# A selective-scan layer with feed-forward on one core: sums over the states moved from SBUF to PSUM, chunks by halves of the channels

## The chip, the cores and the metric

One core of a Trainium2 chip runs one program. The metric is the device time in microseconds of one execution. TensorE (PE in the profile, PEld its weight loads), VectorE (DVE), ScalarE (ACT), GpSimd (POOL) and SyncE (SP, which issues the DMAs) each work through a queue of their own in order and meet at semaphores.

## The reference

Input `x` is 4 x 1024 tokens of 256 numbers, all float32. A Mamba layer with 512 inner channels and 16 states, a residual with layer norm, then a feed-forward of width 1024 with ReLU, again with residual and layer norm:

```python
xz = x @ in_proj_w.T;  xc, z = split(xz)            # 512 channels each
u = silu(causal_conv4(xc) + conv_b)
dt_low, Bp, Cp = split(u @ x_proj_w.T, [16, 32])     # 16 + 16 + 16 columns
delta = softplus(dt_low @ dt_proj_w.T + 2 * dt_proj_b)
state[d, n] = exp(delta[d] * A[d, n]) * state[d, n] + delta[d] * Bp[n] * u[d]   # over the tokens
y[d] = sum_n state[d, n] * Cp[n] + u[d] * D[d]
x1 = layernorm(x + (y * silu(z)) @ out_proj_w.T)
out = layernorm(x1 + relu(x1 @ w1 + b1) @ w2 + b2)
```

## The kernel before

The tokens go in eight units of 512 (two per sequence; the second starts from the first's final states). Channels lie on the partitions in four tiles (KT = 4). A unit `s` has 64 slots `q`: state `n = q // 4`, channel tile `k = q % 4`. Every engine runs through the same units and slots in program order, and beside the scan of unit `s` it does, at slots written out by hand in tables (`X_PE`, `DT_ACT`, `Z_DVE` and so on), the preparation of unit `s + 1` (projection, convolution, u, softplus, rows of B) and the gating, output projection, layer norm and feed-forward of unit `s - 1` in two pairs of 256 tokens (`due_prep`, `due_gate`, `due_post`). A task of a late engine holds up all that stands behind it in that queue.

One slot of the scan runs through five engines:
- SP loads one row of B per state, broadcast to 128 partitions (`load_b`, ring of four).
- GpSimd multiplies `dbu = du * B` (L428; L423 in the last unit), ring of four.
- ScalarE writes `dA = exp(delta * A)` to PSUM (L489, L484), ring of two.
- VectorE scans `h = dA * h + dbu` along the 512 tokens (L675; the last unit in halves of 256, L666), into SBUF.
- When all four tiles of a state are there, TensorE transposes h so that tokens lie on the partitions (L790), 4 x 4 transposes of 128x128 per state, and VectorE adds `acc += hT * C` with C as a number per partition (L622). For the states 1, 4, 8 and 11 (`SHARED`) ScalarE multiplies by C (L500) and GpSimd adds (L436).

```python
666/675  nc.vector.tensor_tensor_scan(h[:, state_no % H_RING, k, :], dA[i % 2][:, :], dbu[:, i % DB_RING, :], ...)
790      nc.tensor.transpose(hT[t % 2][:, c * P:(c + 1) * P], h[:, (NS * g + m) % H_RING, c, t * P:(t + 1) * P], ident[:])
622      nc.vector.scalar_tensor_tensor(out=acc[:, g % 2, t, :], in0=hT[t % 2][:, :], scalar=ct[:, g % 2, t, n:n + 1],
                                        in1=acc[:, g % 2, t, :], op0=ALU.mult, op1=ALU.add)
436      nc.gpsimd.tensor_tensor(acc[:, g % 2, t, :], acc[:, g % 2, t, :], prod[:, (i - 1) % T_RING, :], ALU.add)
```

acc starts as `u * D`, made by TensorE with a diagonal (L869) and copied by ScalarE (L571). The finished sums are transposed back (L882) and multiplied with the gate in one 128x1024 step per pair (L755). The final state of a unit is copied on VectorE (L684, L690). Of the convolution, three channel tiles are taps on VectorE (L704) and one is four matmuls with diagonals made by GpSimd (L402, L813). Softplus is `max(dt, 0) + ln(1 + exp(-|dt|))` with a correction of the rounding of `1 + t`: ScalarE L556 to L558, VectorE L725, L729, then one Ln over all four tiles on ScalarE (L565) and VectorE L737. `du = delta * u` is on GpSimd (L441), in the first unit on VectorE (L742). Layer norm's power of -0.5 is on GpSimd (L445, L448). The residual of the second norm is added on VectorE (L765). All of TensorE's other matmuls are recorded at L773.

## Time and profile before

| | |
|---|---|
| three runs | 1253.17, 1253.57, 1254.41 us (median 1253.57) |
| profiled execution | 1255.7 us, span of the trace 1253.9 us |
| VectorE busy | 1175.1 us, 94% of the span |
| TensorE, GpSimd, ScalarE busy | 972.5, 874.4, 721.9 us |
| granted TensorE clock, mean | 0.88 |
| DMA | 55.43 MB, mean 44 GB/s |

An engine's busy time is the union of its instructions' spans; a matmul's end is modelled, so TensorE's busy time is no measure of its peak. The time of an instruction runs from its start to the end of its writes, and the next one on the same engine starts a little before that. "Idle before" is time in which the engine waited ahead of the instructions of a group, and the name behind the arrow is the work that released it.

### The profile page before, as it was taken

What the parts mean: (1) busy time and instruction counts of PE and PEld (TensorE: products, weight loads), DVE (VectorE), ACT (ScalarE), POOL (GpSimd) and SP (SyncE); (2) the same over time, 40 slices, a digit from 0 to 9 for tenths busy, and PEclk for the clock granted to TensorE, in tenths of its full rate; (3) what the DMA queues carried; (4) which work ended last, traced back from release to release, by engine and by line L of the source; (5) the groups of instructions that cost most, each with busy time, mean ns of one, the idle gap of its engine ahead of it and who ended that gap; (6) DMA issues with size and microseconds to landing.
All of it is one profiled execution on the core that took longest, in us unless ns stands there. A gap on an engine that the chain in (4) does not pass through costs nothing.

```text
span 1253.9 us, 15210 instructions
## 1 busy us (share of the span) xinstructions
PE 972.5 (78%) x4512; PEld 698.2 (56%) x4512; DVE 1175.1 (94%) x1527; ACT 721.9 (58%) x1269; POOL 874.4 (70%) x695
## 2 busy tenths in 40 slices
PE   6468666797878878797778878688777977877887
PEld 2334454466645656465654666455554656656665
DVE  3899999999999999999999999999999999999971
ACT  4655735566557664567555665566645675454532
POOL 1478886877778696787967877786867879665520
PEclk9776678887989898898998979899998989979989
DMA  5111111111111110112101121111101112111000
GB/s 169 39 49 45 50 34 36 33 44 59 34 51 44 34 51 34 51 44 60 34 25 51 44 59 34 51 36 43 51 26 35 51 35 59 34 51 32 28 10 17
DMA packets 40485, 55.43 MB, mean 44 GB/s; under 512 B 5186, under 2 KB 23107, under 8 KB 40404
## 3 DMA queue, kind: packets, MB, share of 16 engines
q1 hardware_dynamic: 40404, 54.46, 14.6%
q8 instruction: 37, 0.61, 0.2%
q14 instruction: 44, 0.36, 0.1%
HBM read 49.99 MB, written 4.46 MB: 43 GB/s over the span
## 4 chain that ended last, share of the span: by engine, by line
DVE 44%; PE 24%; issue 18%; POOL 11%; ACT 1%; DVEq 1%; DMA 0%; SPq 0%; POOLq 0%; ACTq 0%
DVE h L675 16%; DVE acc L622 11%; PE po L773 11%; POOL dbu L428 8%; PE hT L790 7%; PE pp L773 6%; DVE h L666 4%; DVE cv L704 3%; POOL acc L436 3%; DVE sp_w L725 2%; DVE delta L737 1%; DVE zg L748 1%; DVE stats L628 1%; DVE stats L629 1%; DVE state L684 1%
## 5 line engine op out<-in xcount | busy, mean ns | idle before, releaser
L428 POOL TENSOR_TENSOR dbu<-du,bbc 128x512 f32<-128x512 f32 x448 | 580.2, 1309 | 211.9 <-DVE h L675 176.7
L790 PE MATMUL hT<-ident,h 128*128 128x128 f32 x2048 | 341.3, 300 | 212.7 <-DVE acc L622 158.2
L489 ACT ACTIVATE dA<-delta,A 128x512 f32<-128x512 f32 x448 | 308.3, 690 | 330.6 <-DVE h L675 329.7
L790 PEld LDWEIGHTS hT<-ident,h 128*128 128x128 f32 x2048 | 255.2, 154 | 324.4 <-DVE h L675 205.2
L675 DVE TENSOR_TENSOR_SCAN h<-dA,dbu 128x512 f32<-128x512 f32 x256 | 307.1, 1207 | 0.7 <-ACT dA L489 0.7
L622 DVE SCALAR_TENSOR_TENSOR acc<-hT,ct,acc 128x512 f32<-128x512 f32 x400 | 290.4, 726 | 14.7 <-PE hT L790 14.4
L675 DVE TENSOR_TENSOR_SCAN h<-dA,state,dbu 128x512 f32<-128x512 f32 x192 | 241.6, 1269 | 0.0
L436 POOL TENSOR_TENSOR acc<-acc,prod 128x512 f32<-128x512 f32 x112 | 164.1, 1465 | 0.0
L773 PE MATMUL po<-x1T,w 128*128 128x256 f32 x448 | 121.8, 421 | 1.5 <-ACT x1T L591 1.4
L423 POOL TENSOR_TENSOR dbu<-du,bbc 128x512 f32<-128x512 f32 x64 | 81.0, 1275 | 41.4 <-DVE h L666 41.2
L773 PE MATMUL po<-w,hid 128*128 128x256 f32 x448 | 109.1, 387 | 0.1
L773 PEld LDWEIGHTS po<-x1T,w 128*128 128x128 f32 x448 | 90.7, 213 | 20.0 <-ACT hid L597 5.0
L773 PEld LDWEIGHTS po<-w,hid 128*128 128x128 f32 x448 | 82.0, 192 | 25.7 <-issue 14.9
L773 PE MATMUL pp<-xTz,winT 128*128 128x256 f32 x256 | 81.6, 475 | 17.5 <-DVE delta L729 9.0
L484 ACT ACTIVATE dA<-delta,A 128x256 f32<-128x256 f32 x128 | 55.9, 469 | 62.4 <-DVE h L666 61.1
L666 DVE TENSOR_TENSOR_SCAN h<-dA,state,dbu 128x256 f32<-128x256 f32 x128 | 88.4, 731 | 0.0
L500 ACT ACTIVATE prod<-hT,ct 128x512 f32<-128x512 f32 x112 | 75.4, 674 | 17.5 <-PE hT L790 12.8
L773 PEld LDWEIGHTS pp<-xTz,winT 128*128 128x128 f32 x256 | 58.7, 241 | 31.5 <-issue 20.0
L445 POOL TENSOR_TENSOR rs<-rs,mhalf 128x2 f32<-128x2 f32 x16 | 11.2, 699 | 92.6 <-DVE rs L633 92.6
L704 DVE SCALAR_TENSOR_TENSOR cv<-xs,convw,cv 128x512 f32<-128x512 f32 x63 | 73.6, 1168 | 1.5
L773 PE MATMUL pp<-xT,winT 128*128 128x512 f32 x120 | 69.5, 712 | 6.9 <-DMA convb<-in_conv_b 6.9
L773 PE MATMUL po<-woT,zg 128*128 128x256 f32 x208 | 62.8, 456 | 4.3 <-DVE zg L755 4.2
(130 smaller groups left out, 1129.5 us busy)
## 6 DMA issues: line engine op xcount, KB each, us to landing
bbc<-b_rows SPq DMA_DIRECT2D x128, 256.0 KB, 3.2
xT<-in_xT SPq DMA_DIRECT2D x8, 512.0 KB, 3.8
xTz<-in_xT SPq DMA_DIRECT2D x16, 256.0 KB, 3.6
xrT<-in_xT SPq DMA_DIRECT2D x16, 256.0 KB, 4.3
out<-y SPq DMA_DIRECT2D x16, 256.0 KB, 2.2
w<-in_w SPq DMA_DIRECT2D x2, 1024.0 KB
winT<-in_winT SPq DMA_DIRECT2D x2, 512.0 KB, 4.9
woT<-in_woT SPq DMA_DIRECT2D x1, 512.0 KB
```

The source lines that it names most:

```text
L423: nc.gpsimd.tensor_tensor(dbu[:, i % DB_RING, :].rearrange("p (a l) -> p a l", a=2), du[:, s % 2, c:c + 2, half * HL:(half + 1) * HL], b_r ...
L428: nc.gpsimd.tensor_tensor(dbu[:, i % DB_RING, :], du[:, s % 2, k, :], bbc[:, t % B_RING, :], ALU.mult).then_inc(s_db, 1)
L436: nc.gpsimd.tensor_tensor(acc[:, g % 2, t, :], acc[:, g % 2, t, :], prod[:, (i - 1) % T_RING, :], ALU.add).then_inc(s_shared, 1)
L484: step = nc.scalar.activation(dA[i % 2][:, b * HL:(b + 1) * HL], delta[:, s % 2, c + b, half * HL:(half + 1) * HL], ACT.Exp, scale=A[:, c ...
L489: nc.scalar.activation(dA[i % 2][:, :], delta[:, s % 2, k, :], ACT.Exp, scale=A[:, k, n:n + 1]).then_inc(s_da, 1)
L500: nc.scalar.activation(prod[:, (i - 1) % T_RING, :], hT[t % 2][:, :], ACT.Copy, scale=ct[:, g % 2, t, m:m + 1]).then_inc(s_prod, 1)
L622: nc.vector.scalar_tensor_tensor(out=acc[:, g % 2, t, :], in0=hT[t % 2][:, :], scalar=ct[:, g % 2, t, n:n + 1], in1=acc[:, g % 2, t, :], o ...
L666: step = nc.vector.tensor_tensor_scan(h[:, state_no % H_RING, c + b, at:at + HL], dA[i % 2][:, b * HL:(b + 1) * HL], dbu[:, i % DB_RING, b ...
L675: nc.vector.tensor_tensor_scan(h[:, state_no % H_RING, k, :], dA[i % 2][:, :], dbu[:, i % DB_RING, :], 0.0 if first else state[:, KT * n + ...
L704: tap = (nc.vector.scalar_tensor_tensor(out=conv(v, c), in0=xs[:, c, HALO - j:HALO - j + L], scalar=convw[:, c, HALO - j:TAPS - j], in1=co ...
L773: return nc.tensor.matmul(out, lhsT, rhs, start=start, stop=stop)
L790: last = nc.tensor.transpose(hT[t % 2][:, c * P:(c + 1) * P], h[:, (NS * g + m) % H_RING, c, t * P:(t + 1) * P], ident[:])
```

## The change

The scan still runs over eight units, 64 slots each, but a unit now goes by halves of the channels: step `t` (32 per unit) is one half (two tiles) and one state, and the states of the first half all pass before the second half's. (The last unit goes by halves of its tokens instead, with all four tiles.) The sum over the states is no longer taken with tokens on the partitions. Instead the products `h * C` are formed with C as a row broadcast to 128 partitions, and TensorE adds them by transposing matmuls that accumulate in PSUM (`y`, two banks). It starts with `u * D` from ScalarE.

- For the seven states 0, 2, ..., 12 (`POOL_STATES`) the scan writes h to SBUF and GpSimd multiplies two tiles at once (gg). For the other nine the scan writes its result in place over dA in PSUM, and VectorE multiplies (gd).
- dbu is made for two tiles in one GpSimd instruction. dA has three slots instead of two; a slot of the nine states is free only after gd.
- SP loads a row of B and a row of C for each of the 32 steps.
- ScalarE copies y to SBUF at the end of a half, TensorE transposes it back into `pb`, VectorE multiplies with the gate, 128x512 at a time.
- All four convolution tiles are diagonal matmuls on TensorE, u reads PSUM directly.
- Softplus goes tile by tile, with an Ln for each tile; VectorE's three steps per tile work in PSUM; the bias of dt is a row of a matmul over 128 partitions. `ln1` (ln of 2, for the correction) is made in the start.
- z comes as four matmul pairs of 512 columns; b2 and the second residual are put in by ScalarE (`x1b`) and two transposing matmuls per 128 tokens.
- The tables of slots are new; unit 7's last pairs are shifted by `SHIFTS = (15, -31, -3)`.

```diff
-B_RING, DB_RING, H_RING = 4, 4, 3
-SHARED = (1, 4, 8, 11)
+DA_RING, DB_RING, H_RING, GD_RING, GG_RING, B_RING, C_RING = 3, 3, 2, 4, 2, 4, 4
+POOL_STATES = (0, 2, 4, 6, 8, 10, 12)
+CONV_PE, CV_ACT, U_DVE = (2, 3, 6, 7, 9, 12, 17, 19), (6, 7, 10, 11, 16, 17, 20, 21), (6, 11, 15, 20)
+DT_PE, DT_ACT = (29, 35, 36, 45), (31, 32, 34, 35, 36, 38, 39, 43, 44, 48, 50, 52)
+DT_DVE = (32, 34, 35, 38, 39, 42, 46, 47, 49, 50, 51, 52)
+DU_GP = (36, 48, 58, 62)
+UD_ACT, OPEN_PE, EV_ACT = (-8, -3), 4, (35, 36)
+YT_PE, GATE_DVE = (40, 41), (41, 42)
+ACC_VE, ACC_POOL = 3, 6
...
@@ SP @@
+                    t = SPU * s + q // 2 + C_RING - 2
+                    if q % 2 == 0 and 0 <= t < UNITS * SPU:
+                        if t >= C_RING:
+                            if on_pool(t - C_RING):
+                                sp.wait_ge(s_cg, pool_steps(t - C_RING) + 1)
+                            else:
+                                sp.wait_ge(s_cd, own_blocks(2 * (t - C_RING) + 1) + 1)
+                        load_row(cbc, C_RING, t, NS, s_c)
...
@@ GpSimd @@
+                        if t >= DB_RING:
+                            gp.wait_ge(s_scan, 2 * (t - DB_RING) + 2)
+                            nc.gpsimd.tensor_tensor(
+                                dbu[:, t % DB_RING, :].rearrange("p (a l) -> p a l", a=2), du[:, slot_of(s, 2 * half)],
+                                bbc[:, t % B_RING, :].unsqueeze(1).broadcast_to([P, 2, L]),
+                                ALU.mult).then_inc(s_db, 1)
+                    t -= 2
+                    if b == 0 and 0 <= t < UNITS * SPU and on_pool(t):
+                        j = pool_steps(t)
+                        gp.wait_ge(s_scan, 2 * t + 2)
+                        nc.gpsimd.tensor_tensor(
+                            gg[:, j % GG_RING, :].rearrange("p (a l) -> p a l", a=parts),
+                            h[:, j % H_RING, :].rearrange("p (a l) -> p a l", a=parts),
+                            cbc[:, t % C_RING, 0:width].unsqueeze(1).broadcast_to([P, parts, width]),
+                            ALU.mult).then_inc(s_cg, 1)
...
@@ ScalarE @@
+                            if on_pool(old // 2):
+                                act.wait_ge(s_scan, old + 1)
+                            else:
+                                act.wait_ge(s_cd, own_blocks(old) + 1)
+                            nc.scalar.activation(dt_bank(c), t, ACT.Identity, bias=one[:, 0:1]).then_inc(s_w, 1)
+                            nc.scalar.activation(sp_l[:, c % 2, :], t, ACT.Ln, bias=one[:, 0:1]).then_inc(s_ln, 1)
-                        nc.scalar.activation(sp_t[:], sp_t[:], ACT.Ln, bias=one[:, 0:1]).then_inc(s_ln, 1)
...
@@ VectorE @@
+                        if on_pool(t):
+                            out = h[:, j % H_RING, b * L:(b + 1) * L]
+                        else:
+                            out = dA[:, i % DA_RING, :]
+                            nc.vector.tensor_tensor_scan(
+                                out, a0, d0, 0.0 if first else state[:, KT * n + k:KT * n + k + 1],
+                                ALU.mult, ALU.add).then_inc(s_scan, 1)
+                    for i in (i - 1, i) if q % 2 and 0 <= s < UNITS and not on_pool(i // 2) else ():
+                        dve.wait_ge(s_scan, i + 1)
+                        if j >= GD_RING:
+                            dve.wait_ge(s_gd, j - GD_RING + 1)
+                            nc.vector.tensor_tensor(gd[:, j % GD_RING, :], dA[:, i % DA_RING, :],
+                                                    cbc[:, t % C_RING, :], ALU.mult).then_inc(s_cd, 1)
-                    if has_main(g) and not shared(g, j):
-                        accumulate(g, j)
...
@@ TensorE @@
+            def add_rows(g, cols, src, width, first=False):
+                        step = nc.tensor.matmul(y[:, at[0], at[1]:at[1] + P],
+                                                src[:, a * width + tb * P:a * width + (tb + 1) * P], ident[:],
+                                                start=fresh, stop=True, is_transpose=True, skip_group_check=True)
-                        for c in range(KT):
-                            last = nc.tensor.transpose(hT[t % 2][:, c * P:(c + 1) * P], ...)
```

## Rows read from the trace of the kernel before

**Rows 1.** By stretch: us, then PE, PEld, DVE, ACT, POOL busy (instructions), PEclk, DMA share, GB/s.

```profile
0.00:48.30 48.30, 30.52 (x80) 14.32 (x80) 23.40 (x34) 25.43 (x40) 8.33 (x14) 0.87 0.40 124
628.00:773.00 145.00, 117.78 (x561) 85.30 (x560) 142.86 (x185) 88.79 (x152) 111.21 (x88) 0.89 0.15 44
1208.20:1253.90 45.70, 36.18 (x175) 28.99 (x173) 10.63 (x28) 10.88 (x27) 2.07 (x3) 0.97 0.04 12
```

**Rows 2.** Who waited for whom: us in total, times, longest us.

```profile
ACT dA L489 <- DVE h L675: 329.7, 288, 5.6
POOL dbu L428 <- DVE h L675: 176.7, 164, 3.9
```

**Rows 3.** Groups by line and shape, VectorE: busy us, mean ns of one, idle before.

```profile
L675 DVE TENSOR_TENSOR_SCAN h<-dA,dbu 128x512 f32<-128x512 f32 x256 | 307.1, 1207 | 0.7 <-ACT dA L489 0.7
L675 DVE TENSOR_TENSOR_SCAN h<-dA,state,dbu 128x512 f32<-128x512 f32 x192 | 241.6, 1269 | 0.0
L666 DVE TENSOR_TENSOR_SCAN h<-dA,state,dbu 128x256 f32<-128x256 f32 x128 | 88.4, 731 | 0.0
L737 DVE SCALAR_TENSOR_TENSOR delta<-sp_t,ln,delta 128x512 f32<-128x512 f32 x32 | 46.3, 1447 | 2.1 <-ACT sp_t L565 2.1
L765 DVE TENSOR_TENSOR x<-po,x 128x512 f32<-128x512 f32 x14 | 9.5, 675 | 5.3 <-PE po L773 5.3
```

**Rows 4.** VectorE in order of time (start us, us), the start and a middle unit.

```profile
12.12 7.04 DVE L704 SCALAR_TENSOR_TENSOR delta<-xs,convw,delta 128x512 f32<-128x512 f32 x9 [4.81 <-ACT delta L512]
...
30.54 0.69 DVE L725 SCALAR_TENSOR_TENSOR sp_w<-sp_w,sp_t 128x512 f32<-128x512 f32 x1 [6.89 <-ACT sp_w L558]
31.26 0.69 DVE L729 SCALAR_TENSOR_TENSOR delta<-pp,sp_w 128x512 f32<-128x512 f32 x1
...
640.23 0.43 DVE L628 BATCH_NORM_STATS2 stats<-x 128x6 f32<-128x256 f32 x1
...
641.44 1.22 DVE L675 TENSOR_TENSOR_SCAN h<-dA,dbu 128x512 f32<-128x512 f32 x1
...
644.35 1.21 DVE L675 TENSOR_TENSOR_SCAN h<-dA,dbu 128x512 f32<-128x512 f32 x1
645.48 0.14 DVE L684 COPY state<-h 128x4 f32<-128x4 f32 x1
645.53 0.74 DVE L622 SCALAR_TENSOR_TENSOR acc<-hT,ct,acc 128x512 f32<-128x512 f32 x1
646.19 2.33 DVE L675 TENSOR_TENSOR_SCAN h<-dA,dbu 128x512 f32<-128x512 f32 x2
```

**Rows 5.** Groups by line and shape, ScalarE.

```profile
L489 ACT ACTIVATE dA<-delta,A 128x512 f32<-128x512 f32 x448 | 308.3, 690 | 330.6 <-DVE h L675 329.7
L557 ACT ACTIVATE sp_t<-sp_t 128x512 f32<-128x512 f32 x32 | 20.2, 630 | 1.0
L489 ACT ACT_TABLE_LOAD x8 | 10.3, 1283 | 0.1
L565 ACT ACT_TABLE_LOAD x7 | 9.0, 1283 | 0.1
```

**Rows 6.** GpSimd in order of time, while VectorE scans and accumulates.

```profile
620.63 5.09 POOL L428 TENSOR_TENSOR dbu<-du,bbc 128x512 f32<-128x512 f32 x4
```

**Rows 7.** Groups by line and shape, GpSimd.

```profile
L436 POOL TENSOR_TENSOR acc<-acc,prod 128x512 f32<-128x512 f32 x112 | 164.1, 1465 | 0.0
L445 POOL TENSOR_TENSOR rs<-rs,mhalf 128x2 f32<-128x2 f32 x16 | 11.2, 699 | 92.6 <-DVE rs L633 92.6
L402 POOL TENSOR_TENSOR diagW<-ident,convw 128x512 f32<-128x512 f32 x1 | 1.0, 1041 | 5.5 <-DVE convb L638 5.5
```

**Rows 8.** Groups by line and shape, TensorE.

```profile
L790 PE MATMUL hT<-ident,h 128*128 128x128 f32 x2048 | 341.3, 300 | 212.7 <-DVE acc L622 158.2 <-DVE h L675 37.5 <-ACT prod L500 16.0
L773 PE MATMUL pp<-xs,diagW 128*128 128x512 f32 x56 | 35.3, 789 | 0.0
```

**Rows 9.** The page, DMA issues: count, KB each, median us to landing.

```profile
bbc<-b_rows SPq DMA_DIRECT2D x128, 256.0 KB, 3.2
```

More of the change, by code:

```diff
@@ L144, in build, with due_z, due_half, due_rows @@
-def build(nc, x_d, xT_d, winT_d, convw_d, convb_d, xpT_d, dtT_d, dtb_d, alog_d, dskip_d, woT_d, w1_d, b1_d, w2_d,
+def due_z(s, q, tasks, last):
+    for c, at in enumerate(last if s == LAST else tasks):
+        if 0 <= s < UNITS and q == at:
+            return s, c
+    return None
+def due_half(s, q, *tasks):
+    return [(g, half, c) for g in (s - 1, s, s + 1) if 0 <= g < UNITS for half in range(2)
+            for c, at in enumerate(tasks) if QS * (s - g) + q - HS * half == at]
+def due_rows(s, q, tasks, last=None):
+    found = []
+    for w in (s - 2, s - 1, s):
+        for p in range(2) if 0 <= w < UNITS else ():
+            special = 2 * w + p - (2 * LAST - 1)
+            if last and w == LAST:
+                slots = last[p]
+            elif last is None and special >= 0:
+                slots = [at + SHIFTS[special] for at in tasks[0]]
+            else:
+                slots = tasks[p]
+            found += [(w, p, c) for c, at in enumerate(slots) if QS * (s - 1 - w) + q == at]
+    return found
@@ new lines, in single, with on_pool, pool_steps, own_blocks @@
+def single(tasks):
+    return [(at,) for at in tasks]
+def on_pool(t):
+    return t % NS in POOL_STATES
+def pool_steps(t):
+    return len(POOL_STATES) * (t // NS) + sum(n < t % NS for n in POOL_STATES)
+def own_blocks(i):
+    t = i // 2
+    return 2 * (t - pool_steps(t)) + (0 if on_pool(t) else i % 2)
+def keeps_state(t):
+    s, half = t // SPU, t % SPU // NS
+    return s % 2 == 0 or (s == LAST and half == 0)
+def kept(t):
+    return KEPT[t]
+KEPT = []
+for step in range(UNITS * SPU):
+    of_pool, of_own = KEPT[-1] if KEPT else (0, 0)
+    KEPT.append((of_pool + (keeps_state(step) and on_pool(step)), of_own + 2 * (keeps_state(step) and not on_pool(step))))
@@ L232, in build @@
         s_cp = sem("s_cp")
-        s_cv = [sem(f"s_cv{c}") for c in range(KT)]
-        s_c = sem("s_c")
-        s_s = sem("s_s")
+        s_cv = sem("s_cv")
         s_u = sem("s_u")
@@ L246, in build @@
         s_du = sem("s_du")
-        s_udp = sem("s_udp")
-        s_ud = sem("s_ud")
         s_b = [sem(f"s_b{i}") for i in range(B_RING)]
+        s_c = [sem(f"s_c{i}") for i in range(C_RING)]
         s_da = sem("s_da")
@@ L773, in mm @@
                 return nc.tensor.matmul(out, lhsT, rhs, start=start, stop=stop)
+            def add_rows(g, cols, src, width, first=False):
+                step = None
+                for tb in range(width // P):
+                    for a in range(src.shape[1] // width):
+                        at = tb // 2, (tb % 2) * PW + cols + a * P
+                        if g == LAST:
+                            at = tb, cols + a * P
+                        fresh = first and a == 0 and (g == LAST or tb % 2 == 0)
+                        step = nc.tensor.matmul(y[:, at[0], at[1]:at[1] + P],
+                                                src[:, a * width + tb * P:a * width + (tb + 1) * P], ident[:],
+                                                start=fresh, stop=True, is_transpose=True, skip_group_check=True)
+                return step
```

1147 lines of the change are left out of this document (573 added, 574 removed).

## The prediction

> **What bounds the kernel now.** I read the stretches first, then who waited for whom, then the durations by line and shape, and last the order of time on two engines. The span of 1253.9 us has three parts [rows 1]: 48.3 us before the first scan, 1159.9 us in which the eight units pass, and 45.7 us after the last scan. A unit in the middle takes 145.0 us, and VectorE is busy for 142.9 of them, GpSimd for 111.2, ScalarE for 88.8, TensorE for 117.8. The longest waits all point the same way: ScalarE's exponentials waited 329.7 us and GpSimd's products 176.7 us for VectorE's scans [rows 2]. So VectorE sets the pace, and a change pays only by what it takes from VectorE, until another engine is as full.
>
> **VectorE, step by step.** Instructions overlap a little, so I price by the distance of starts. A scan from zero starts at 644.35 and the next instruction at 645.48: 1.13 us. The copy of four final states costs 0.05, the accumulation 0.66 [rows 4]. A scan that starts from a kept state is 0.06 longer (1269 against 1207 ns), so 1.20 [rows 3].
> - The scans stay: 64 per unit. Four units from zero, 4 x 64 x 1.13 = 289; three from a kept state, 3 x 64 x 1.20 = 230; the last unit has 128 half-width scans at 731 ns, less 0.06 of overlap, 128 x 0.67 = 86. Together 605 us.
> - Out go the accumulations, 50 per unit in the full units. In come the multiplications by a row of C (gd) for nine of 16 states, 36 per unit of 128x512, with one operand in PSUM. The nearest row is the plain tensor operation with a PSUM operand, 675 ns [rows 3], so 0.62 by distance: 36 x 0.62 = 22.3, over eight units 179 us.
> - The three convolution taps on three tiles per unit leave VectorE for TensorE; so does the add of the residual.
> - Preparation keeps u (4), softplus (now 12 small steps instead of 12), the gate of z (4) and the product with the gate (4 of 128x512 instead of two of 128x1024): 24 x 0.62 = 14.9 per unit. All of them now have a PSUM operand, so none should show the stretched 1447 ns of the two-SBUF step [rows 3]. Four sets of row moments per unit at 1.21 (640.23 to 641.44) [rows 4] are 4.8. Over eight units 158, of which the first unit's 16 steps, 10 us, lie in the start: 148 us.
> - The copies of final states become about 160 small ones (the own states of the units whose state is kept): 13 us with 0.08 each.
>
> The sum is 605 + 179 + 148 + 13 = 945 us, 118 per unit. Unknown is the scan that writes PSUM, since no instruction of VectorE writes PSUM here. Reading from it costs nothing: beside each other, 0.69 us with SBUF operands alone and 0.69 with one in PSUM [rows 4]. For writing, the nearest row is ScalarE's: an exponential into PSUM takes 690 ns, into SBUF 630 [rows 5]. I take 0 (the reading row is of the same engine) and keep +0.06 x 288 scans = +17 us for the range; a gain of the same size is the other end.
>
> The Trainium skill speaks against this part: its page VectorE: DVE Perf Modes, section on the TRN2 errata, gives VectorE a larger fixed cost when it takes an operand from PSUM (120 cycles) than with SBUF alone (58). By that, an estimate, the steps of softplus and u that move to PSUM, 16 per unit, would add 8 us over the units; the two rows of 0.69 us don't show that difference.
>
> **GpSimd.** Now it makes dbu for two tiles at once, 32 instructions of 128x1024 per unit instead of 64 of 128x512, and adds 14 of 128x1024 per unit for the products with C of the seven even states up to 12 (gg). It loses the 16 additions of the shared sums per unit. No row has 128x1024. Undisturbed, four of 128x512 take 5.09 us, so 1.27 each [rows 6]. Upper end 2 x 1.27 = 2.54; lower end twice the 1.04 us of the mask product in the start, 2.08 [rows 7]. I take 2.4, near the upper end because the row is of the same operands, less one fixed part. Per half unit: 23 x 2.4 = 55.2, two products du at 1.22, two powers at 0.65 (699 ns less overlap) [rows 7], 59.0 in all, or 118 per unit. So GpSimd becomes exactly as full as VectorE.
>
> **How the two meet.** In the first 13 steps of a half, GpSimd needs 20 x 2.4 plus about 3 = 51 us where VectorE needs 26 scans, 12 products and 8 us of other work, 46; in the last three (13, 14, 15, all VectorE's own) VectorE needs 6 x 1.18 + 6 x 0.62 + 1.8 = 12.6 and GpSimd 7.2. New waits stand in both queues: gg waits for the scans two steps back, and behind it is the next dbu, which the scans want; gd waits for TensorE's accumulation four blocks back, and behind it are the next scans. Without any lead the half takes 51 + 12.6 = 63.6, 127 per unit; with a full lead 118. The ring of three dbu pairs gives GpSimd a lead of up to three instructions, 7.2 us, over the stretch it would lose. I take the middle, 122.
>
> **ScalarE.** dA stays 64 per unit, with a ring of three, but an own state's slot is free only after its product. The softplus has one Ln per tile instead of one per unit. Before, every Ln costs a table load and every return to Exp another, 1283 ns each: seven loads at the Ln's line (the first unit's stands ahead of it) and eight at the exponential's [rows 5]; now four Lns per unit lie among exponentials, so eight loads, 10.3 us, against 2.6. In slots 31 to 52 ScalarE then has 22 dA at 0.63 = 13.9, the softplus 20 x 0.55 = 11.0, loads 10.3 and some 7 of other work: 42 us, and at 122 per unit those slots last 22 x 1.91 = 42. A Ln blocks the exponentials for 1.28 + 0.6 + 1.28 = 3.2 us; the three slots hold some 3 to 4 us of VectorE's work. So most hides; I add 2.5 us per unit.
>
> The Trainium skill's page ScalarE: Activation LUTs, section on table sets, says that one set holds both exp and ln, so that exp after ln needs no load. By that half of the loads would vanish, an estimate of 5 us per unit on ScalarE and about 20 us of time at most; the eight loads at the exponential's line after the Lns show that this program loads again.
>
> **TensorE.** 256 transposes per unit stay, now of products, accumulating, at 341.3/2048 = 0.167 us of busy time each. Added are 12 convolution matmuls per unit at 35.3/56 = 0.63, 7.6 us [rows 8], and eight transposes of the residual; gone are 32 of diagD, the bias rows and the narrow z matmuls, about as much. So it stays near 118 busy per unit, which in 126 leaves little. In slots 2 to 19 all the convolutions lie among the accumulations, and the ring of four gd covers two own steps. I add 1.5.
>
> **DMA.** Rows of C double the broadcasts and half units double them again, 512 of up to 256 KB for 128. One lands in 3.2 us [rows 9]. SP asks for B three steps and for C two steps ahead, each step about 3.8 us; in its queue the loads stand behind waits for a product (gd or gg) two steps back, which is done by then. I count nothing; if that cover is gone, VectorE and GpSimd wait on rows at up to 3.2 us each.
>
> **Ends.** Before the first scan: six more table loads in the chain of four tiles, 7.7 us; the convolutions, 12 x 0.63 = 7.6 on TensorE, replace nine taps on VectorE, 7.04 us [rows 4]; the first dbu is longer by 1.1 and VectorE's own du goes. 48.3 becomes about 56. After the last scan, 175 matmuls take 36.2 of 45.7 us [rows 1]; pair 0's last feed-forward comes earlier, 32 matmuls of 0.21 = 6.7 us, so 39.
>
> **Sum.** 56 + 8 x (122 + 2.5 + 1.5) + 39 = 56 + 1008 + 39 = 1103 us of span. The profiled execution took 1255.7 us with a span of 1253.9, 1.8 more; the median of the runs, 1253.57, is 2.1 below that execution. So 1103 + 1.8 - 2.1, and I predict **1103 us**.
>
> **Rivals.**
> - ScalarE sets the pace around the softplus. For it: 42 us of work in 42 us, and loads that nothing shortens. Against: its exponentials now wait 329.7 us for the scans, so it has room to run ahead. If no load hides, 10.3 instead of 2.5 per unit, 8 x 7.8 = 62 more: **1165 us**.
> - GpSimd's wide instructions run at the disturbed price, and the kernel is slower than before. VectorE and GpSimd do disturb each other: the shared sums took 1465 ns where 1270 is undisturbed [rows 6, 7]. At 2 x 1465 = 2.93 a half takes 23 x 2.93 + 3.8 = 71.2, a unit 142.4 + 8 = 150, in all 95 + 1203 = **1298 us**. It decides from 2.82 us on: (1253.9 - 95) / 8 = 144.9 per unit, less 8, halved, less 3.8, over 23. Against it: while VectorE scanned and used one SBUF operand, GpSimd kept to 1.27, and after the change nearly all of VectorE's steps are of that kind.
>
> **Chances.** The forecast, 1050 to 1145, has 0.66. ScalarE's rival, up to 1190, has 0.18. Partial mishaps between that and 1250 have 0.07, the slower rival 0.07, no change 0.02. The range of 1050 to 1190 holds both of the first: its low end is 56 + 945 + 39 = 1040 with a little coupling, its high end takes 2.54 per wide instruction (+6.4 per unit, 1155) with PSUM's +17 us or the ScalarE rival. About 0.2% is what a measurement of this kernel can tell from no change. Faster: 0.66 + 0.18 + 0.07 = 0.91; same 0.02; slower 0.07.
>
> **What would show it.** Right: first scan near 56 us; GpSimd's 128x1024 at 2.35 to 2.5; scans into PSUM at 1.2; VectorE and GpSimd both busy for over 90% of a unit of 120 to 130; 32 Ln loads. Wrong: scans into PSUM well over 1.3, wide instructions near 2.9, VectorE idle behind dA for over 5 us per unit or behind TensorE's gd ring, or waits for C rows.

## The result, and the profile after

The changed kernel takes **1134.18 us** (median of four runs, 1132.14 to 1135.20), the kernel before 1253.99 us beside it: a ratio of 0.904, interval 0.9022 to 0.9058. The prediction was 1103 us with a range of 1050 to 1190. The direction and the range held; the point was 31 us too low. The profiled execution took 1133.7 us with a span of 1131.7 us.

First the stretches, by the same view as [rows 1]: the start up to the first scan, one unit in the middle, and what lies behind the last scan.

```profile
core 0: us, PE busy (x) PEld busy (x) DVE busy (x) ACT busy (x) POOL busy (x), PEclk, DMA share, GB/s
0.00:64.65 64.65, 40.98 (x73) 15.38 (x74) 11.70 (x20) 39.12 (x54) 13.26 (x20) 0.81 0.36 109
445.80:572.80 127.00, 110.22 (x551) 80.75 (x550) 118.75 (x148) 90.15 (x156) 113.14 (x54) 0.95 0.47 146
1081.00:1131.70 50.70, 34.43 (x144) 28.10 (x142) 6.43 (x23) 10.27 (x25) 2.07 (x3) 0.80 0.03 11
```

Held against [rows 1], the start grew from 48.3 to 64.65 us, the main part fell from 1159.9 to 1016.4 us (1081.0 less 64.65, 127.0 a unit against 145.0), and the end grew from 45.7 to 50.7 us. VectorE is busy for 118.75 of 127 us and GpSimd for 113.14: the change took 24 us a unit from VectorE and left GpSimd's time about as it was (111.2 us before), so that the two are now nearly equal. Neither engine is busy all the time.

The groups that the prediction had to price, by line and shape (busy us, mean ns of one, idle before); they answer to [rows 3, 5, 7].

```profile
L709 DVE TENSOR_TENSOR_SCAN dA<-dA,dbu 128x512 f32<-128x512 f32 x144 | 172.5, 1217 | 18.4 <-ACT dA L517 9.3 <-POOL dbu L423 9.2
L709 DVE TENSOR_TENSOR_SCAN h<-dA,dbu 128x512 f32<-128x512 f32 x112 | 133.2, 1210 | 5.7 <-POOL dbu L423 3.7 <-ACT dA L517 2.1
L737 DVE TENSOR_TENSOR gd<-dA,cbc 128x512 f32<-128x512 f32 x252 | 165.3, 679 | 1.0 <-PE y L816 1.0
L660 DVE TENSOR_SCALAR nm<-mv 128x2 f32<-128x2 f32 x32 | 16.5, 516 | 1.1
L423 POOL TENSOR_TENSOR dbu<-du,bbc 128x1024 f32<-128x1024 f32 x224 | 524.8, 2366 | 0.0
L436 POOL TENSOR_TENSOR gg<-h,cbc 128x1024 f32<-128x1024 f32 x112 | 264.6, 2363 | 26.7 <-DVE h L709 23.1 <-DVE h L702 3.2
L600 ACT ACT_TABLE_LOAD x32 | 41.1, 1283 | 0.6
L517 ACT ACT_TABLE_LOAD x29 | 37.2, 1283 | 0.5
```

A scan in place in PSUM costs 1217 ns and one into SBUF 1210: writing PSUM costs VectorE's scan 7 ns. GpSimd's wide product takes 2.366 us, less than twice the 1.27 us of the narrow one in [rows 6]. One row is odd: the scaling of two means, 128x2 numbers, takes 516 ns in the mean, where its fastest took 169.

Waits in the main part (a selection; us in total, times, longest us), by the view of [rows 2]. Where ScalarE's dA waited 329.7 us for VectorE's scans, it now waits 84.9 us for VectorE's product gd, which frees the slot. GpSimd's dbu, which waited 176.7 us for the scans, now has no wait for them among the longest; its gg waits 23.1 us.

```profile
POOL rs L443 <- DVE rs L661: 54.2, 15, 5.6
ACT dA L517 <- DVE gd L737: 84.9, 43, 3.8
POOL gg L436 <- DVE h L709: 23.1, 27, 3.4
DVE dA L709 <- ACT dA L517: 15.9, 26, 0.8
DVE stats L654 <- PE pb L943: 14.9, 15, 4.7
DVE dA L709 <- POOL dbu L423: 9.2, 13, 1.5
```

VectorE's own waits are short and have many owners: ScalarE's dA, the output projection on TensorE, GpSimd's dbu. No one of them carries the gap between 118.75 and 127. GpSimd's longest is for the variance, which VectorE hands over for the power of -0.5.

### The profile page after: what moved, and what is told of

Read it like the earlier page. It is cut to its first block and busy times, and to the rows that moved or that the text cites. A ratio compares the mean times of both kernels' runs of the same rounds, so it can differ in the third digit from the quotient of the medians.

```text
span 1131.7 us, 14658 instructions
## 1 busy us (share of the span) xinstructions
PE 918.2 (81%) x4416; PEld 660.8 (58%) x4416; DVE 963.3 (85%) x1421; ACT 750.1 (66%) x1378; POOL 921.7 (81%) x446
## 5 line engine op out<-in xcount | busy, mean ns | idle before, releaser
L423 POOL TENSOR_TENSOR dbu<-du,bbc 128x1024 f32<-128x1024 f32 x224 | 524.8, 2366 | 0.0
L517 ACT ACTIVATE dA<-delta,A 128x512 f32<-128x512 f32 x448 | 302.1, 687 | 95.8 <-DVE gd L737 84.9
L436 POOL TENSOR_TENSOR gg<-h,cbc 128x1024 f32<-128x1024 f32 x112 | 264.6, 2363 | 26.7 <-DVE h L709 23.1
L816 PE MATMUL y<-ident,gd 128*128 128x128 f32 x1152 | 180.7, 285 | 29.7 <-DVE gd L737 28.5
L709 DVE TENSOR_TENSOR_SCAN dA<-dA,dbu 128x512 f32<-128x512 f32 x144 | 172.5, 1217 | 18.4 <-ACT dA L517 9.3
L816 PEld LDWEIGHTS y<-ident,gd 128*128 128x128 f32 x1152 | 143.3, 147 | 68.7 <-DVE gd L737 39.4
L737 DVE TENSOR_TENSOR gd<-dA,cbc 128x512 f32<-128x512 f32 x252 | 165.3, 679 | 1.0 <-PE y L816 1.0
L709 DVE TENSOR_TENSOR_SCAN dA<-dA,state,dbu 128x512 f32<-128x512 f32 x108 | 136.2, 1279 | 12.0 <-ACT dA L517 6.6
L709 DVE TENSOR_TENSOR_SCAN h<-dA,dbu 128x512 f32<-128x512 f32 x112 | 133.2, 1210 | 5.7 <-POOL dbu L423 3.7
L816 PE MATMUL y<-ident,gg 128*128 128x128 f32 x896 | 126.6, 288 | 1.0 <-POOL gg L436 1.0
L709 DVE TENSOR_TENSOR_SCAN h<-dA,state,dbu 128x512 f32<-128x512 f32 x84 | 105.3, 1272 | 3.2 <-ACT dA L517 3.0
L417 POOL TENSOR_TENSOR dbu<-du,bbc 128x1024 f32<-128x1024 f32 x32 | 75.0, 2362 | 1.4 <-DVE dA L702 1.3
```

The source lines that it names most:

```text
L417: nc.gpsimd.tensor_tensor(dbu[:, t % DB_RING, :].rearrange("p (a l) -> p a l", a=KT), du[:, at:at + 2, :, half * HL:(half + 1) * HL].rearr ...
L423: nc.gpsimd.tensor_tensor(dbu[:, t % DB_RING, :].rearrange("p (a l) -> p a l", a=2), du[:, slot_of(s, 2 * half)], bbc[:, t % B_RING, :].un ...
L436: nc.gpsimd.tensor_tensor(gg[:, j % GG_RING, :].rearrange("p (a l) -> p a l", a=parts), h[:, j % H_RING, :].rearrange("p (a l) -> p a l", ...
L517: nc.scalar.activation(dA[:, i % DA_RING, :], delta[:, slot_of(s, k), b, :], ACT.Exp, scale=A[:, k, n:n + 1]).then_inc(s_da, 1)
L709: nc.vector.tensor_tensor_scan(out, a0, d0, 0.0 if first else state[:, KT * n + k:KT * n + k + 1], ALU.mult, ALU.add).then_inc(s_scan, 1)
L737: nc.vector.tensor_tensor(gd[:, j % GD_RING, :], dA[:, i % DA_RING, :], cbc[:, t % C_RING, :], ALU.mult).then_inc(s_cd, 1)
```

## Experiments on which engine sets the pace

**One tap in the kernel before.** Of the nine taps that VectorE did per unit, six are left out in units 1 to 7.

```diff
-                        for j in range(1, TAPS):
+                        for j in range(1 if v == 0 else HALO, TAPS):
```

> The kernel before, with two of the three convolution taps on VectorE left out in units 1 to 7 (tiles 0 to 2): 42 instructions of 1168 ns, less 0.05 of overlap, 47 us of VectorE. If VectorE set the pace of the kernel before, 1254 becomes 1207, and the taps' move to TensorE by itself is worth some 70 us of the 120 gained. If something else was as near the bound, 1225 to 1250.

Measured: 1212.27 us, ratio 0.9664 [0.9637, 0.969] against the kernel before, as all ratios here: 41.7 us less for 47 us of VectorE's work. So VectorE did set the pace before, at nearly one for one, as the prediction read from [rows 1, 2]. These were 42 of the 63 taps that stood beside scans, so at the same rate, an estimate, all of them would be worth 41.7 x 63/42 = 63 of the 120 us that the whole change gave.

**Six and eight states on GpSimd instead of seven**, two kernels.

```diff
-POOL_STATES = (0, 2, 4, 6, 8, 10, 12)
+POOL_STATES = (0, 2, 4, 6, 8, 10)
...
+POOL_STATES = (0, 2, 4, 6, 8, 10, 12, 14)
```

> The changed kernel with six of the 16 states' products on GpSimd instead of seven (state 12 goes to VectorE). VectorE gets 32 gd more, 19 us, GpSimd loses 16 gg, 37 us. V, VectorE sets the pace and GpSimd's waits are slack: 1134 + 19 = 1153. G, GpSimd sets it: 1100 to 1125.

> The changed kernel with eight states on GpSimd (state 14 too). VectorE loses 32 gd, 19 us, GpSimd gets 16 gg, 37 us. V: 1134 - 19 = 1115, as long as GpSimd's 13 us of waits a unit take the 4.6 more. If both are about equally near the bound, as the prediction had it: 1125 to 1150, and the six-state run is slower too, so that seven is the best. G: 1160 to 1170.

Measured: 1151.26 us with six (ratio 0.9174 [0.916, 0.9187], 17 us slower than the change) and 1142.81 us with eight (0.9112 [0.9096, 0.9129], 9 us slower). Between the first scan and the end of the last, six states give VectorE 18.9 us more to do than the change (busy 964.2 us against 945.3) and make the stretch 19.0 us longer: what is added to VectorE comes out in full. Eight states take away only 8.9 us (936.5), because VectorE's copies and scalings from SBUF to SBUF, which a section below looks into, take 41.8 us instead of 32.2; and VectorE's open waits, the time in which it is not busy, grow from 71.1 to 88.6 us. So work moved from VectorE to GpSimd no longer comes out, though part of the 9 us is owed to the small instructions and not to GpSimd's own work. Of the three, seven is the fastest, and GpSimd alone does not set the pace.

**Without the Ln's table loads.** In units 1 to 7 the Ln is replaced by a Tanh, so softplus is left out there and with it the reloading.

```diff
-nc.scalar.activation(sp_l[:, c % 2, :], t, ACT.Ln, bias=one[:, 0:1])
+nc.scalar.activation(sp_l[:, c % 2, :], t, ACT.Tanh if v else ACT.Ln, bias=one[:, 0:1])
```

> The changed kernel, with Tanh in the place of Ln in the softplus of units 1 to 7, so that no table is loaded in the main part: 56 loads of 1.28 us, 10.3 us a unit, leave ScalarE. The prediction counted 2.5 us a unit: 17 us, 1117. S, ScalarE sets the pace around the softplus: 50 to 70 us, 1065 to 1085. G: only GpSimd's waits for delta, 20.6 us, can go, 1115 to 1130.

Measured: 1129.82 us, ratio 0.9007 [0.8983, 0.9032], only 4.4 us less. Seven units hold 56 loads of 1283 ns, 72 us of ScalarE; nearly all of it lies beside other engines' work. ScalarE does not set the pace.

**The power later.** GpSimd takes the power of -0.5 ahead of its product with C and some slots later.

```diff
-POW1_GP = (14, 19)
+POW1_GP = (16, 20)
+                    for w, p, _ in due_rows(s, q, single(POW1_GP), single(LAST_POW1_GP)):
...
                     t -= 2
                     if b == 0 and 0 <= t < UNITS * SPU and on_pool(t):
...
-                    for w, p, _ in due_rows(s, q, single(POW1_GP), single(LAST_POW1_GP)):
```

> The changed kernel, with the powers in GpSimd's queue behind one more dbu and ahead of gg: the first norm's at slots 16 and 20 instead of 14 and 19. The powers come at the same time for ScalarE, but GpSimd does 2.3 us of work in each wait of 4.8 and 3.0. G: two waits of 2.3 us less per unit in seven units, about 33 us, 1101. V, and a rival S by which ScalarE sets the pace: no change, 1130 to 1136.

Measured: 1137.02 us, ratio 0.9066 [0.9045, 0.9086], no gain. In the main part GpSimd's wait for the first norm's variance fell from 54.2 to 39.3 us and its wait for the scans rose from 23.1 to 36.8 us. The wait moved, and the time did not fall. It is not a clean test of that wait alone: VectorE's three copies of the convolution's left edge (L674), which took 1.1 to 1.2 us each in the change, took 3.6 to 3.8 here, and VectorE was busy for some 6.5 us longer in the main part. Theory G's 33 us are far off all the same.

**More room in the rings.** Four dbu buffers for three, five rows of B and C for four, gg three steps behind its dbu for two.

```diff
-DA_RING, DB_RING, H_RING, GD_RING, GG_RING, B_RING, C_RING = 3, 3, 2, 4, 2, 4, 4
+DA_RING, DB_RING, H_RING, GD_RING, GG_RING, B_RING, C_RING = 3, 4, 2, 4, 2, 5, 5
-                    t -= 2
+                    t -= 3
-ACC_VE, ACC_POOL = 3, 6
+ACC_VE, ACC_POOL = 3, 8
```

> After, with more room between the engines: four dbu buffers for three, five B and five C rows for four, GpSimd's multiply by C three steps behind its dbu instead of two, its adds on TensorE two slots later. Same work. If the roughly 9 us a unit that VectorE idles come from GpSimd's short lead (it waited 23 us in the main part for a scan that it had to follow, and VectorE 13 us for dbu), VectorE loses that wait and the time falls by 8 to 13 us, to 1121 to 1126. If VectorE's idle time is the sum of small waits for ScalarE's dA (24 us) and TensorE's banks (22 us), which this does not touch, the time stays at 1131 to 1137, and GpSimd's wait only moves from the scan to a dbu buffer.

Measured: 1156.46 us, ratio 0.9212 [0.9186, 0.9239], 22 us slower, which neither theory had (its profiled execution, the fastest of the four, took 1150.29). VectorE's work is the same, 947.0 us busy in the main part against 945.3 in the change; its open waits grew from 71.1 to 86.0 us. So no gain from a longer lead shows, but the edit moved gg as well, and does not try the rings alone. One event stands out in GpSimd's and then VectorE's order of time (start us, us), at the border of two units:

```profile
569.78 1.30 POOL L451 TENSOR_TENSOR du<-delta,u 128x512 f32<-128x512 f32 x1
571.01 6.99 POOL L423 TENSOR_TENSOR dbu<-du,bbc 128x1024 f32<-128x1024 f32 x3
```

```profile
573.01 5.02 DVE L674 COPY xs<-xs 128x12 f32<-128x12 f32 x1
577.94 1.21 DVE L709 TENSOR_TENSOR_SCAN h<-dA,dbu 128x512 f32<-128x512 f32 x1
```

A copy of 12 numbers per partition holds VectorE for 5.02 us, from 573.01 to 578.03, and GpSimd's third dbu ends at 578.00. Alone, in the start, the same line took 0.16 us. Three such copies cost 4.9 us each more than that, 3.8 more each than in the change. They do not explain the loss, since other small instructions stood shorter: all copies and scalings from SBUF to SBUF took 31.2 us here and 32.2 in the change. The loss shows as more waiting for ScalarE's dA (33.7 against 21.0 us in the scans' rows) and for a step of softplus (7.6 against 1.0 us); why ScalarE came later stays open.

## Experiments on VectorE's small instructions

**No powers on GpSimd.** It was meant to test whether GpSimd sets the pace: the powers are left out, VectorE caps the variance plus epsilon at 1 instead, so the rows are not normalised.

```diff
-nc.vector.tensor_scalar(rs, mv[:, :, 1], EPS, None, ALU.add).then_inc(s_var, 1)
+nc.vector.tensor_scalar(rs, mv[:, :, 1], EPS, 1.0, ALU.add, ALU.min).then_inc(s_var, 1)
...
-nc.gpsimd.tensor_tensor(rs1[:, p], rs1[:, p], mhalf[:], ALU.pow).then_inc(s_rs1, 1)
-nc.gpsimd.tensor_tensor(rs2[:, p], rs2[:, p], mhalf[:], ALU.pow).then_inc(s_rs2, 1)
```

> The changed kernel, with GpSimd's 32 powers of layer norm left out (the factor is the variance plus epsilon, capped at 1, from VectorE; so the rows are not normalised). Theory G, GpSimd sets the pace of the main part: its queue stands still 54 us in front of the first norm's powers (15 waits) and works 21 us on all of them, and dbu stands behind; without them the time falls from 1134 to about 1070 (1060 to 1090), where VectorE's 118 us a unit is the next bound. Rival V, VectorE sets the pace and what GpSimd waits is slack: 1125 to 1134.

Measured: 1163.74 us, ratio 0.928 [0.9255, 0.9306]. Less work on GpSimd, and the kernel is **29.6 us slower** than the change. From the first scan to the end of the last, first in the change and then here (columns as in the stretches above):

```profile
64.65:1081.12 1016.47, 842.96 (x4204) 617.46 (x4203) 945.33 (x1380) 700.71 (x1299) 906.36 (x424) 0.93 0.43 134
64.47:1113.57 1049.10, 868.30 (x4204) 633.45 (x4203) 977.95 (x1380) 700.83 (x1299) 888.67 (x395) 0.91 0.40 130
```

The stretch is 32.6 us longer and VectorE is busy for 32.6 us more, with as many instructions; its open waits are the same, 71.1 us (the end of the program is 3.9 us shorter). So the loss lies inside VectorE's instructions. The groups of VectorE show where (by line and shape), and the order of time, VectorE's and then GpSimd's, shows why.

```profile
L654 DVE TENSOR_SCALAR nm<-mv 128x2 f32<-128x2 f32 x32 | 50.2, 1569 | 1.1
L655 DVE TENSOR_SCALAR rs<-mv 128x2 f32<-128x2 f32 x32 | 7.2, 225 | 0.0
```

```profile
453.83 0.15 DVE L653 BATCH_NORM_AGGREGATE mv<-stats 128x2 f32<-128x6 f32 x1
454.01 2.28 DVE L654 TENSOR_SCALAR nm<-mv 128x2 f32<-128x2 f32 x1
456.21 0.15 DVE L655 TENSOR_SCALAR rs<-mv 128x2 f32<-128x2 f32 x1
```

```profile
453.92 2.35 POOL L436 TENSOR_TENSOR gg<-h,cbc 128x1024 f32<-128x1024 f32 x1 [1.56 <-DVE h L703]
456.23 2.35 POOL L423 TENSOR_TENSOR dbu<-du,bbc 128x1024 f32<-128x1024 f32 x1
```

The scaling of the mean begins at 454.01, just behind GpSimd's gg at 453.92, and holds VectorE for 2.28 us, until GpSimd's instruction is over (the next one starts at 456.23). The aggregation, also from SBUF to SBUF, took 0.15 us in the same stretch. Of the 32 scalings of the mean, 21 took over 2.1 us in this run and six in the change; and every copy or scaling of at most 16 numbers a partition that was stretched, in the traces of both kernels and of all runs, ended between 0.02 and 0.04 us after the end of a GpSimd instruction. In the change GpSimd mostly stood still at exactly this place, because it waited for the variance that comes right behind: its wait of 54.2 us protected VectorE. The Trainium skill's page SBUF — State Buffer, section Who interferes with whom, says that VectorE's copies and scalings can run in modes that take a pair of ports shared with GpSimd, and that whichever of the two issues first holds the pair for its whole instruction while the other is blocked; the trace agrees, with 0.17 us alone and 2.28 us beside gg.

**The same without the small scalings on VectorE.** ScalarE copies mean and a constant scale; as above, rows are shifted and not scaled.

```diff
-nc.vector.tensor_scalar(nm, mv[:, :, 0], -1.0, None, ALU.mult)
-nc.vector.tensor_scalar(rs, mv[:, :, 1], EPS, None, ALU.add).then_inc(s_var, 1)
...
+link(nc.scalar.activation(nm, mv[:, :, 0], ACT.Copy, scale=-1.0))
+link(nc.scalar.activation(rs, mv[:, :, 1], ACT.Identity, bias=one[:, 0:1], scale=0.0))
```

> The run without GpSimd's powers once more (1163.7 us, 30 slower than the changed kernel), but the two small VectorE instructions that scale the mean and the variance between SBUF tiles are gone: ScalarE copies them (three small instructions for two). Rows are shifted and not scaled, so two normalisations are left out. If the 30 us came from VectorE's small SBUF-to-SBUF scalings, which stood 1.57 us in the mean beside a GpSimd that no longer paused (0.17 alone), then VectorE loses about 32 x 1.8 = 57 us of such time, and the time falls to 1115 to 1130, under the changed kernel's 1134. If leaving out the powers cost time for another reason (GpSimd's new place in the order, its waits for the scans), it stays at 1150 to 1165.

Measured: 1111.15 us, ratio 0.8857 [0.8831, 0.8883]: 52.6 us less than the run before it. VectorE had spent 57.4 us on the two lines (50.2 for the mean, 7.2 for the variance), of which 64 instructions at 0.16 would be 10. So the 30 us of the first run came from these waits. Between the first scan and the end of the last, VectorE is busy for 925.3 of 997.6 us, 20.0 and 18.9 us less than in the change: the gain over the change, too, is what VectorE shed. How much of it needed GpSimd without its powers, this pair does not separate. The two runs together show the mechanism; the first alone had only shown that the theory of the full GpSimd was too simple.

## Experiments on the two ends

**A light start.** Unit 0's convolution with one tap of four, and Tanh for its Ln, so both are left out there.

```diff
-for j in (2 * part, 2 * part + 1):
+for j in (2 * part, 2 * part + 1) if v else (TAPS - 1,) if part else ():
...
-ACT.Ln
+ACT.Ln if v else ACT.Tanh
```

> The changed kernel; in unit 0 three of the four convolution taps are left out on TensorE, and Tanh stands for Ln. The rest is as before. It tests the two terms of the start. Taps: 48 matmuls are left out as 24 passes a tap and tile in pairs of 0.43 us, 10.3 us, so the first softplus begins near 26 instead of 36.6 us. Loads: seven of 1.28 us, 9.0, so from there to the first scan 19 instead of 28.1 us. First scan near 46, time near 1115. If the convolution hides behind ScalarE's steps the first term is 0 to 4 us.

Measured in a single execution: 1114.85 us; the first scan stands at 46.99 instead of 64.65, ScalarE's first softplus step at 27.13 instead of 36.58. Of the 17.7 us, 9.5 come ahead of the first softplus step, from the convolution, and 8.2 behind it, from the loads: eight of 1.28 us are gone there, one more than expected, and a wait of 0.9 us for TensorE is new.

**Pair 0's last feed-forward later.** In the change it stands ahead of the last pair's chain; here its second half goes behind the last pair's output projection, into a bank of y that is free by then.

```diff
-F2_PE, R2_DVE = ((30, 31, 33, 35), (57, 58, 60, 62)), ((37, 38), (64, 65))
+F2_PE, R2_DVE = ((30, 31, 33, 35), (57, 58, 60, 62), (12, 13, 14, 15)), ((37, 38), (64, 65), (17, 18))
...
+            if (w, p) == (LAST, 0):
+                return y[:, 0, :]
```

> The changed kernel; the second feed-forward product of unit 7's first pair, with its norm and store, moves behind the last pair's output projection, into a bank of y, and the last pair's transposes wait for their own bank alone. If the first pair's work in front of the last pair's chain makes the tail 50.7 us instead of 39, the tail becomes 42 to 45, time 1126 to 1129. If the last pair's own chain is the length, no change.

Measured: 1128.34 us, ratio 0.8988 [0.8972, 0.9004], 5.8 us less. TensorE in order of time, first the change, then this run:

```profile
1084.75 3.62 PE L805 MATMUL pb<-w,hid 128*128 128x256 f32 x16
1088.20 0.38 PE L992 MATMUL pb<-ident,x1b 128*128 128x128 f32 x2
1092.42 1.09 PE L932 MATMUL pb<-ident,yT 128*128 128x128 f32 x4 [3.83 <-ACT y L471]
1093.30 1.06 PE L932 MATMUL pa<-ident,yT 128*128 128x128 f32 x4
1095.15 3.78 PE L805 MATMUL pb<-woT,zg 128*128 128x256 f32 x8 [0.78 <-DVE zg L784]
1098.72 0.63 PE L943 MATMUL pb<-ident,xz 128*128 128x128 f32 x2
1099.15 2.98 PE L805 MATMUL pb<-woT,zg 128*128 128x256 f32 x8
```

```profile
1090.62 3.78 PE L807 MATMUL pb<-woT,zg 128*128 128x256 f32 x8 [0.78 <-DVE zg L786]
...
1094.51 1.89 PE L807 MATMUL y<-w,hid 128*128 128x256 f32 x8
1096.23 1.89 PE L807 MATMUL pb<-woT,zg 128*128 128x256 f32 x8
```

In the change the last transposes of y wait until 1092.42 for the norm of pair 0, which waits for its matmuls up to 1088.58, and the output projection's two times eight records begin at 1095.15. In the run they begin at 1090.62. The first eight take 3.78 us in both, at a granted clock of 0.50, behind an idle stretch of TensorE (3.83 us in the change) and two short pieces of work. That is twice the 1.89 us that the same shape takes at a granted clock of 1.00; the two levels of the clock are 1.2 and 2.4 GHz. The second eight take 2.98 us in the change, at 0.62 in the mean, and 1.89 in the run at 1.00, where other matmuls fill the gap. The granted clock behind the last product is 0.80 in the change and 0.87 here, and that stretch is 41.9 us long instead of 49.4; the main part ended 2.9 us later.

**Both ends.** This tail, and unit 0's softplus in two sweeps, exp for all four tiles and then Ln for all four, in banks that are free in the start.

```diff
+FIRST_DT_PE, FIRST_DU_GP = (29, 30, 31, 32), (50, 53, 74, 78)
+FIRST_DT_ACT = (31, 35, 42, 32, 36, 45, 33, 37, 48, 34, 38, 51)
+FIRST_DT_DVE = (43, 44, 45, 46, 47, 48, 49, 50, 51, 52, 53, 54)
...
+            return (pb[:], y[:, 0, :])[c - 2] if v == 0 and c >= 2 else dt_bank(c)
```

> Complete kernel: the tail of the run before (pair 0's last feed-forward behind the last pair's output projection) and, new, unit 0's softplus in two sweeps: absolute value, relu and exp of all four tiles, then identity and ln of all four, in four banks that lie idle at the start (conv banks) with the spare product ring as buffer; the constant ln1 is made at the head of the second sweep, and two of unit 0's four du products go behind the first dbu. If the start is held by ScalarE's chain with a pair of table loads for each tile (the reading of after: 5.67 us a tile, first softplus at 36.6, first scan at 64.65), then the sweeps take 4 x 2.07 and one load less a tile, the first scan stands at about 54.7, and the time is 1128.3 - 10 = 1118 (1115 to 1122). If the start is held elsewhere, by VectorE's three steps a tile or by GpSimd's du and dbu, the first scan comes at 60 or later and the time is 1124 or more.

Measured: 1119.31 us, ratio 0.8927 [0.8904, 0.895]. ScalarE in order of time in the change and in this run, and VectorE's first scan in this run:

```profile
36.58 0.60 ACT L592 ACTIVATE sp_t<-pa 128x512 f32<-128x512 f32 x1 [1.21 <-PE pa L805]
...
58.66 0.72 ACT L600 ACTIVATE sp_l<-sp_t,one 128x512 f32<-128x512 f32 x1
```

```profile
35.72 0.60 ACT L608 ACTIVATE gd<-pa 128x512 f32<-128x512 f32 x1 [1.22 <-PE pa L823]
...
39.55 2.39 ACT L612 ACTIVATE gd<-gd 128x512 f32<-128x512 f32 x4
41.96 1.28 ACT L616 ACT_TABLE_LOAD   x1
...
47.79 0.70 ACT L618 ACTIVATE sp_t<-gd,one 128x512 f32<-128x512 f32 x1
...
49.73 1.28 ACT L534 ACT_TABLE_LOAD   x1
```

```profile
54.80 1.21 DVE L727 TENSOR_TENSOR_SCAN h<-dA,dbu 128x512 f32<-128x512 f32 x1
```

From the first softplus step to the last Ln the change takes 22.8 us (36.58 to 59.38), this run 12.8 (35.72 to 48.49): the loads between the tiles are gone. The first scan comes at 54.80, where 54.7 was expected.

**Both ends and no small scalings on VectorE.** The complete kernel with both ends mended and with what the experiments on the small instructions taught: ScalarE scales mean and output weights and copies the left edge of the convolution, GpSimd adds epsilon ahead of its power.

```diff
-nc.vector.tensor_copy(xs[:, :, 0:HALO], xs[:, :, L:L + HALO]).then_inc(s_halo, 1)
+nc.scalar.activation(xs[:, :, 0:HALO], xs[:, :, L:L + HALO], ACT.Copy).then_inc(s_halo, 1)
...
-nc.vector.tensor_scalar(nm, mv[:, :, 0], -1.0, None, ALU.mult)
+link(nc.scalar.activation(nm, mv[:, :, 0], ACT.Copy, scale=-1.0))
...
+nc.gpsimd.tensor_tensor(rs1[:, p], mv1[:, p, :, 1], epst[:], ALU.add).then_inc(s_a, 1)
```

> Complete kernel: the run with both ends mended (1119.3 us), and every small VectorE instruction that only copies or scales from SBUF to SBUF taken from VectorE: ScalarE scales the mean and the output weights and copies the convolution's left edge, GpSimd adds the epsilon ahead of its power. VectorE loses by the rows of the changed kernel 32 x 0.52 for the mean, 32 x 0.16 for the variance, 3.4 for three copies and 4.8 for the weights, about 30 us, of which some 22 are waits for GpSimd; GpSimd gains four additions a unit, some 3 us a unit at 0.7 each. If VectorE sets the pace and the waits were real cost, the time falls by 15 to 25 us, to 1094 to 1104. If GpSimd, at 113 of 127 us a unit and now 116, is the next bound or the order of the two engines is, it falls by less than 8 us, to 1111 or more.

Measured: 1107.60 us, ratio 0.8828 [0.8806, 0.885], the best of all, 26.6 us under the change and 11.7 under the run before it: between the two theories. A unit in its middle, by stretch:

```profile
437.83:564.77 126.94, 110.20 (x553) 80.08 (x552) 116.22 (x143) 91.26 (x162) 115.23 (x59) 0.95 0.45 146
```

VectorE is busy for 116.22 us and GpSimd for 115.23 of 126.94. The same stretch, from one u to the same u of the next unit, is 128.51 us in the change (VectorE 120.25, GpSimd 114.59), so of the 4.0 us a unit that VectorE shed, 1.6 came out at the end. Over the main part VectorE is busy for 32.8 us less than in the run before it (918.1 against 950.9), the length falls by 8.5 us, and VectorE's open waits grow from 67.3 to 91.6 us. With the engines this even, each still waits some 11 us a unit, VectorE for ScalarE's dA, for TensorE and for GpSimd.

## Why the prediction was right in direction and range, and 31 us low

**The bound.** That VectorE set the pace before was right: 47 us taken from it gave 41.7. Of the signs that the prediction named for being right, the wide product, the scans into PSUM and the 32 Ln loads came; VectorE is busy for 93.5% of a unit, GpSimd for 89% where over 90% was named; the first scan, named near 56 us, came at 64.65. Of the signs for being wrong none came: VectorE's scans wait 3.0 us a unit for dA (23.9 in all), gd 1.0 us in all for its ring, and no wait for a row of C is among the long ones.

**VectorE's work.** Predicted 945 us in the main part, and the trace shows 945 busy. The agreement is partly luck, because two errors cancel. Of the busy time some 20 us are waits for GpSimd inside small instructions: 32 x (0.516 - 0.169) = 11.1 for the mean, 32 x (0.229 - 0.155) = 2.4 for the variance, about 3 for three copies, and most of the 4.77 us of the scaling of the weights, which took 1.33 before. The true work is thus about 925, 2% under the sum. The scan into PSUM costs 7 ns more, 0 as taken and not the +0.06 us of ScalarE's row. The step of softplus that took 0.69 us with SBUF operands alone ([rows 4], L725) takes 0.68 and 0.69 with one in PSUM (L755, 32 instructions), so no cost of reading PSUM shows. The Trainium skill's page VectorE: DVE Perf Modes, section on the TRN2 errata, has a larger fixed cost there, by which the prediction estimated 8 us; the trace does not show that cost. The 8 us counted 16 steps a unit that move to PSUM; they are 12, since one of softplus's three steps a tile read PSUM before ([rows 4], L729), so by the same page the estimate should have been 6.

**GpSimd.** The wide product was taken at 2.4 us and took 2.366 and 2.363. The rival with 2.93 us falls: nearly all of VectorE's large steps have an operand in PSUM, and no stretch shows in GpSimd's products beside them. That the operands in PSUM are the reason is argued and not tried. What the prediction did not see is the other direction: VectorE's small steps are disturbed by a GpSimd that no longer pauses.

**How the two meet.** 122 was taken for VectorE and GpSimd together, 118 of work and 4 of coupling, and 4 more for ScalarE and TensorE, 126 in all; measured were 127.0. The sum was right within 1%, its parts were not. Four of VectorE's eight were to come from the Ln's loads and TensorE; taking the loads away gave 4.4 us in seven units, 0.6 a unit where 2.5 stood. The coupling is larger than 4: VectorE waits 8.9 us a unit openly and 2.5 inside its small instructions. The open waits of the main part stay at 71 to 72 us in the change, with six states, without the Ln's loads and in both runs without the powers, however much VectorE has to do there. They grow to 88.6 us with eight states and to 91.6 in the best run. So more work on VectorE comes out one for one; less work there comes out where GpSimd is relieved too, as without its powers (20.0 us less, 18.9 out), and little of it where GpSimd is not (32.8 less, 8.5 out). The ring of dbu, by which the prediction reasoned, is not shown to be the limit: a larger one, with gg moved too, gained nothing. Which dependence is, the runs leave open; the waits have at least three owners: 23.9 us for dA, 21.8 for two tasks of TensorE, 12.9 for dbu.

**ScalarE as the bound, 1165 us.** It falls with the same run. After the change the program has 32 loads at the Ln and 33 at the exponentials (29 at dA, four at softplus). The Trainium skill's page ScalarE: Activation LUTs, section on table sets, names a set that holds both exp and ln, by which exp after Ln needs no load; this program's loads do not show that, before or after.

**The start, 56 predicted, 64.65 measured.** The step that failed is "the convolutions, 12 x 0.63 = 7.6 on TensorE, replace nine taps on VectorE, 7.04". The 0.63 came from a row of 56 records [rows 8] and was read as one matmul, but a float32 matmul of 512 columns leaves two records: four matmuls of a tile are eight records, 3.43 us apart from tile to tile in the start. Nor do they replace the taps one for one. Before, three tiles' taps ran on VectorE beside the one tile of matmuls; now all four tiles stand in one queue:

```profile
16.55 3.60 PE L805 MATMUL pa<-xs,diagW 128*128 128x512 f32 x8
...
26.85 3.60 PE L805 MATMUL y<-xs,diagW 128*128 128x512 f32 x8
```

Three more tiles are 10.3 us, and the first softplus step begins 8.1 us later than before (36.58 against 28.49), where the prediction's two terms, 7.6 and 7.04, leave 0.6. The loads were priced nearly right, though not counted right: ten stand between the convolution and the first scan and two did before, so eight more and not six; from the first softplus step to the first scan the time grew by 8.3 us (28.1 against 19.8), and 7.7 for loads with 1.1 for dbu, less VectorE's own du, stood for it. With two loads in the place of ten, the two sweeps took 10 us out of the chain (10.3 for eight loads).

**The end, 39 predicted, 50.7 measured.** The step that failed is "pair 0's last feed-forward comes earlier, 32 matmuls of 0.21 = 6.7 us". It does not: its matmuls run from 1079.66 to 1088.58, around the end of the scans, and the shared bank puts its norm in front of the last pair's chain. Moving it gave 5.8 us of time; the end fell by 7.5, and the main part was 3.0 us longer. The clock adds to it: granted 0.80 in this stretch where 0.97 stood in [rows 1], with TensorE idle between the chain's short pieces.

The errors add up: 8.4 in the main part, 8.65 in the start, 11.7 in the end, 28.7 of span, and the median stands 2.5 above the profiled span where 0.3 below was assumed. The two ends are shown by runs that mend them; of the main part, the waits inside the small instructions are shown, the owner of the open ones is not.

## What to carry to other kernels

When a change fills a second engine to the height of the first, forecast the unit from what the two wait for each other and not from the fuller one; here some 9 us of open waits a unit stood on 118 of work. Price the two ends of a program by their own chains: work moved to an engine that is idle in the middle may stand alone at the ends, on the slower clock, and in one queue. And before an engine's pause is closed, ask who uses it: taking the powers from GpSimd made the kernel 30 us slower until the small scalings left VectorE too.

## What was not expected of the hardware

VectorE's copies and scalings from SBUF to SBUF, down to 128x2 numbers, stand until GpSimd's running instruction is over: 0.17 us alone, up to 2.4 us beside one wide product, and 5.0 us over parts of three when they follow each other closely. The Trainium skill's page SBUF — State Buffer has the rule in Who interferes with whom, for the one instruction that holds the ports; the copy of 5.02 us began within the first of GpSimd's three products and got in behind the third, so there the measurement goes further than the rule. Such waits count as busy time in the profile and not as idle time, and the mean against the fastest of a group gives them away. The trace of the kernel before had them already, with the fastest at 135 and 168 ns:

```profile
L684 DVE COPY state<-h 128x4 f32<-128x4 f32 x64 | 19.5, 305 | 0.0
L632 DVE TENSOR_SCALAR nm<-mv 128x2 f32<-128x2 f32 x32 | 12.0, 374 | 1.1
```

Aggregations of the same size (0.14 to 0.19 us) and copies out of PSUM (141 to 156 ns in 144 of them) were never stretched.
